# Graph network kernel: adjacency stored by 48 partitions, the first layer begun inside the adjacency stage, attention chains by groups of four blocks and tile sets in pairs

## What was changed

A node's two halves of sources now lie side by side in adj, which has 64 rows of 50 slots a block instead of 128 rows of 26. VectorE's row one-hots of the lower half are shifted by one, so that 50 neighbouring partitions hold all slots; one store takes 48 of them and two more take one each. A piece is loaded by two DMAs of 64 partitions. The order of the pieces is a list now: the first four of chunk 0 are multiplied between octets of the last four blocks, the first four of chunk 1 follow, then the fifth pieces of both. In the attention the exponents and scales of a block are formed for four blocks at once, and the product with the features follows every second set.

```diff
-AHEAD = 3
-FREE = NB - 4
+AHEAD = 4
+FREE = NB - 6
+SLOTS = 2 * NB
+LONG = SLOTS // 16 * 16
+LEAD = 2 * AHEAD
...
 LATE = 2
+GB = 4
...
+ORDER = [(0, c, q) for c in range(2) for q in range(AHEAD)] + [(0, c, AHEAD) for c in range(2)]
+ORDER += [(l, c, q) for l in range(LAYERS) for c in range(NCH) for q in range(NPC) if (l, c) not in ((0, 0), (0, 1))]
...
 def half_stores(h, n):
-    return 64 * len(range(h, n, RH))
+    return 96 * len(range(h, n, RH))
+def group_of(k):
+    return slice(k * GB, min(NB, (k + 1) * GB))
+def ends_group(j):
+    return j % GB == GB - 1 or j == NB - 1
...
     rec_d = dram("rec_d", (P * RW + U, REC), BF16)
-    adj = dram("adj", (NB, P, HIP * P), F32)
+    adj = dram("adj", (NB, U, SLOTS * P), F32)
...
-            am, lg = sb("am", [P, 2, H, U], F32, c), sb("lg", [P, 2, H, U], F32, c)
+            am, lg = sb("am", [P, 3, H, U], F32, c), sb("lg", [P, 2, H, U], F32, c)
...
-            mx, sm = sb("mx", [P, 2, H], F32, c), sb("sm", [P, 3, H], F32, c)
-            fm, fe = sb("fm", [P, 2, 2, H], F32, c), sb("fe", [P, 2, 2, H], F32, c)
+            mx, sm = sb("mx", [P, NB, H], F32, c), sb("sm", [P, NB, H], F32, c)
+            fm, fe = sb("fm", [P, 2, GB, H], F32, c), sb("fe", [P, 2, GB, H], F32, c)
+            den = sb("den", [P, 2, GB, H], F32, c)
...
+        def chunk_bank(n):
+            return bank[5 + n] if n < 2 else bank[n % 2]
+        def place_of(i):
+            return i % AHEAD if i < LEAD else (i - LEAD + AHEAD) % RING
+        def pieces_count(i):
+            return 32 * sum(place_of(k) == place_of(i) for k in range(i + 1))
...
             def load_piece(n):
-                c, q = n // NPC % NCH, n % NPC
-                if n >= RING:
-                    sp.wait_ge(s["pc_used"], n - RING + 1)
+                l, c, q = ORDER[n]
+                if n >= RING or AHEAD <= n < LEAD:
+                    sp.wait_ge(s["pc_used"], (n - RING if n >= LEAD else n - AHEAD) + 1)
                 w = len(blocks_of(c)) * P
-                sp.dma_start(pieces[:, n % RING, :, 0:w], adj[q * PC:(q + 1) * PC, :, c * BANK:c * BANK + w].rearrange("j p n -> p j n"))\
-                    .then_inc(s[f"pc{n % RING}"], 16)
+                for d in range(2):
+                    n0 = d * NB * P + c * BANK
+                    sp.dma_start(pieces[d * U:(d + 1) * U, place_of(n), :, 0:w],
+                                 adj[q * PC:(q + 1) * PC, :, n0:n0 + w].rearrange("j u n -> u j n")).then_inc(s[f"pc{place_of(n)}"], 16)
+            def load_early(k):
+                for h in range(RH):
+                    sp.wait_ge(s[f"adj{h}"], half_stores(h, 2 * PC * (ORDER[k][2] + 1)))
+                load_piece(k)
...
                             load_attr(EPRE // 2 + RE + n)
                         sp.wait_ge(s["oct_sb"], 4 * (n + 1))
                         for c in range(2):
-                            for d in range(2):
-                                r0 = c * U + d * HIP
-                                d0 = d * U + c * HP + hf * HP // 2
-                                sp.dma_start(adj[j, d0:d0 + HP // 2, :].rearrange("d (i n) -> i d n", n=P),
-                                             rows[n % RH][r0:r0 + HIP, :, :, :].rearrange("i o v n -> i (o v) n")).then_inc(s[f"adj{n % RH}"], 16)
+                            u0, r0 = c * HP + hf * HP // 2, c * U + 1
+                            sp.dma_start(adj[j, u0:u0 + HP // 2, 0:LONG * P].rearrange("u (s n) -> s u n", n=P),
+                                         rows[n % RH][r0:r0 + LONG, :, :, :].rearrange("s o v n -> s (o v) n")).then_inc(s[f"adj{n % RH}"], 16)
+                            for k in range(LONG, SLOTS):
+                                sp.dma_start(adj[j, u0:u0 + HP // 2, k * P:(k + 1) * P].rearrange("u (s n) -> s u n", n=P),
+                                             rows[n % RH][r0 + k:r0 + k + 1, :, :, :].rearrange("s o v n -> s (o v) n"))\
+                                    .then_inc(s[f"adj{n % RH}"], 16)
                     if j == FREE:
                         sp.wait_ge(s["elog_sb"], NQ)
                         sp.wait_ge(s["eaT_ps"], NE)
-                        for h in range(RH):
-                            sp.wait_ge(s[f"adj{h}"], half_stores(h, 2 * PC * AHEAD))
-                        for n in range(AHEAD):
-                            load_piece(n)
+                        load_early(0)
+                    if j >= FREE:
+                        load_early(j - FREE + 1)
+                for k in range(NB - FREE + 1, LEAD):
+                    load_early(k)
...
+            def piece(i, ks):
+                l, c, q = ORDER[i]
+                if ks[0] == 0:
+                    pe.wait_ge(s[f"pc{place_of(i)}"], pieces_count(i))
+                w = len(blocks_of(c)) * P
+                for k in ks:
+                    b = q * PC + k
+                    m = pe.matmul(chunk_bank(l * NCH + c)[:, 0:w], (xs, xa, xb)[l][:, b, :], pieces[:, place_of(i), k, 0:w],
+                                  start=(b == 0), stop=(b == NB - 1))
+                if ks[-1] == PC - 1:
+                    m.then_inc(s["pc_used"], 1)
             def adjacency():
                 turn_records(0)
                 turn_records(1)
@@ -706,18 +762,19 @@
                 for j in range(NB):
                     for hf in range(2):
                         n = 2 * j + hf
-                        octet(n, 0)
-                        if q < NS:
-                            logits(q)
-                            q += 1
-                        octet(n, 1)
-                        if q < NS:
-                            logits(q)
-                            q += 1
-                        octet(n, 2)
-                        octet(n, 3)
-                        if hf == 0 and j + 2 < NB:
-                            turn_records(j + 2)
+                        for o in range(4):
+                            octet(n, o)
+                            if o < 2 and q < NS:
+                                logits(q)
+                                q += 1
+                            if o == 3 and hf == 0 and j + 2 < NB:
+                                turn_records(j + 2)
+                            if j >= NB - AHEAD and hf * 4 + o in (1, 3, 4, 5, 6):
+                                i, k = j - (NB - AHEAD), (1, 3, 4, 5, 6).index(hf * 4 + o)
+                                if i == 0 and k == 0:
+                                    pe.wait_ge(s["ld_x"], 48)
+                                    pe.wait_ge(s["eaT_sb"], NE)
+                                piece(i, (k,))
...
             def layers():
-                for l in range(LAYERS):
-                    cur = (xs, xa, xb)[l]
-                    for c in range(NCH):
-                        n = l * NCH + c
...
+                for i in range(AHEAD, len(ORDER)):
+                    l, c, q = ORDER[i]
+                    n = l * NCH + c
+                    if q == 0 and n == 2:
+                        pe.wait_ge(s["oct_sb"], 8 * NB)
+                    if q == 0 and n >= 4:
+                        pe.wait_ge(s["yT_sb"], n - 1)
+                    if l and c == 0 and q == 0:
+                        chunk_turned(l - 1, NCH - 1)
+                        pe.wait_ge(s["xb_sb"], l * NCH)
+                    piece(i, range(PC))
+                    if n == 2 and q < 2:
...
+                        turn_sources()
...
-                        if 1 <= j <= NB and q >= LATE:
-                            product(j - 1, (q - LATE) * NB // (SETS - LATE), (q - LATE + 1) * NB // (SETS - LATE))
+                        if 1 <= j <= NB and q >= LATE and q % 2 == 1:
+                            product(j - 1, (q - 1 - LATE) * NB // (SETS - LATE), (q - LATE + 1) * NB // (SETS - LATE))
...
-                act.wait_ge(s["pc_used"], (n + 1) * NPC)
+                act.wait_ge(s["pc_used"], ends_chunk(n))
...
                     act.wait_ge(s["yt_ps"], n - 1)
-                act.copy(yT[:, n % 2, 0:w], bank[n % 2][:, 0:w]).then_inc(s["yT_sb"], 1)
+                act.copy(yT[:, n % 2, 0:w], chunk_bank(n)[:, 0:w]).then_inc(s["yT_sb"], 1)
...
-                    act.wait_ge(s["scale_sb"], j - 1)
-                act.activation(ex[:, j % 2, :, :], am2[:, j % 2, :, :], ACT.Exp)
-                act.activation(fe[:, j % 2, :, :], fm[:, j % 2, :, :], ACT.Exp).then_inc(s["e_sb"], 1)
+                    act.wait_ge(s["sum_sb"], j - 1)
+                act.activation(ex[:, j % 2, :, :], am2[:, j % 2, :, :], ACT.Exp).then_inc(s["e_sb"], 1)
                 act.drain()
                 m = act.activation(Z16[:, j % 2, 0, :, :], ex[:, j % 2, :, :], ACT.Copy, scale=UP)
                 m.then_inc(s["zhi_sb"], 1)
+                if ends_group(j):
+                    k, n = j // GB, group_of(j // GB).stop - group_of(j // GB).start
+                    act.wait_ge(s["f_sb"], k + 1)
+                    if k:
+                        act.wait_ge(s["scale_sb"], k)
```

(100 more changed lines are left out.)

## The computation

```python
def spmm(x):
    msgs = edge_weight[:, None] * x[dst]
    return segment_sum(msgs, src, num_segments=N)
acc = cur = x
for _ in range(3):
    cur = spmm(cur); acc = acc + cur
x = layernorm(x + acc)
h = (x @ W_node.T).reshape(N, 4, 32); e = (edge_attr @ W_edge.T).reshape(E, 4, 32)
att = sum(concat([h[src], h[dst], e], -1) * a, -1)
att = where(att > 0, att, 0.2 * att)
m = maximum(segment_max(att, dst), 0.0)
ex = exp(att - m[dst])
denom = segment_sum(ex, dst) + (E - deg)[:, None] * exp(-m)
h_prime = segment_sum((ex / denom[dst])[:, :, None] * h[src], dst)
out = layernorm(x + h_prime.reshape(N, 128))
```

## Where the time went without the edit

| | |
|---|---|
| median of 3 runs (lowest to highest) | 1497.89 us (1495.62 to 1499.53) |
| profiled execution: its own time, its span | 1496.82 us, 1495.0 us |
| busy: TensorE, VectorE, ScalarE, GpSimd | 1266.3, 964.7, 643.5, 203.7 us |
| mean granted clock of TensorE | 0.941 |
| adjacency stage, stretch 200 to 250 us: VectorE, TensorE busy, DMA share | 48.97 us, 42.55 us, 0.82 |
| layers, stretch 450 to 500 us: TensorE busy, DMA share | 50.00 us, 1.01 |
| last octet copied out by ScalarE | 370.2 us |
| last 24 stores issued by SyncE | 360.1 to 391.7 us |

### One profiled run, no edit

One profiled execution on the slowest core, in us unless ns is written; L12 is line 12 of the kernel. 1 busy time (PEld: TensorE's weight loads), 2 busy tenths in 40 slices (PEclk: granted clock), 3 DMA queues, 4 the chain that ended last, 5 costly groups with the idle time before them and its releaser, 6 DMA issues.

```text
span 1495.0 us, 48872 instructions
## 1 busy us (share of the span) xinstructions
PE 1266.3 (85%) x21961; PEld 868.7 (58%) x21961; DVE 964.7 (65%) x1386; ACT 643.5 (43%) x1210; POOL 203.7 (14%) x177
## 2 busy tenths in 40 slices
PE   3698888866599999999998899946888888898896
PEld 2366666665244454454445899935666666566564
DVE  7699999997000010000112899979999999989993
ACT  6466666643010000001112000016778777888786
POOL 7411111100000000000000000033333333322000
PEclk9899999989799999999999899977999999999998
DMA  6968888878889599859892577710000000000000
GB/s 214 349 179 215 222 227 213 201 175 230 223 309 387 197 359 343 298 187 387 297 362 65 168 219 223 215 39 13 14 14 14 14 14 14 14 14 10 28 4 26
DMA packets 221549, 250.26 MB, mean 167 GB/s; under 512 B 47163, under 2 KB 150073, under 8 KB 221206
## 3 DMA queue, kind: packets, MB, share of 16 engines
q1 hardware_dynamic: 216454, 236.39, 50.6%
q0 software_dynamic: 4000, 10.54, 2.3%
q10 hardware_dynamic: 880, 0.13, 0.1%
HBM read 197.88 MB, written 49.14 MB: 165 GB/s over the span
## 4 chain that ended last, share of the span: by engine, by line
PE 46%; DVE 26%; DVEq 14%; DMA 5%; issue 4%; ACT 2%; SPq 2%; POOL 1%; ACTq 0%; POOLq 0%
PE banks L770 26%; DVE Lq L1475 6%; DVEq L1457 6%; PE banks L807 5%; DVE L L1306 4%; DVE Hw L1316 4%; PE banks L839 4%; DVEq L1436 4%; PE banks L697 3%; PE banks L850 3%; DVEq L1311 3%; DMA lob<-slp 2%; PE banks L809 1%; SPq L345 1%; PE banks L640 1%
## 5 line engine op out<-in xcount | busy, mean ns | idle before, releaser
L1123 ACT COPY Att<-banks 128x800 f32<-128x800 f32 x400 | 319.2, 831 | 99.4 <-PE banks L839 98.2
L839 PE MATMUL banks<-Hx,Lq 64*128 64x100 f16 x6400 | 220.0, 213 | 68.3 <-DVE Hx L1484 65.8
L839 PEld LDWEIGHTS banks<-Hx,Lq 64*128 64x128 f16 x6400 | 163.0, 97 | 142.4 <-DVE Hx L1484 76.4
L697 PE MATMUL banks<-L,Hw 128*52 128x128 bf16 x4800 | 175.0, 232 | 59.4 <-DVE Hw L1316 58.8
L850 PE MATMUL banks<-Att,xa 128*32 128x128 f32 x5000 | 214.2, 287 | 0.0
L697 PEld LDWEIGHTS banks<-L,Hw 128*52 128x52 bf16 x4800 | 152.3, 112 | 94.5 <-DVE Hw L1316 63.8
L1484 DVE TENSOR_TENSOR Hx<-Hq,wdup 128x3328 f16<-128x3328 f16 x100 | 194.6, 1988 | 3.7
L1005 ACT COPY rows<-banks 116x512 f32<-116x512 f32 x200 | 117.6, 588 | 119.5 <-PE banks L697 114.9
L807 PE MATMUL banks<-Tp,lob 128*128 128x100 bf16 x2418 | 148.5, 208 | 9.4 <-DVE sel L1423 7.0
L770 PE MATMUL banks<-pieces,xs 128*128 128x512 f32 (+1 forms) x350 | 138.4, 555 | 18.4 <-DMA pieces<-adj 17.7
L807 PEld LDWEIGHTS banks<-Tp,lob 128*128 128x128 bf16 x2418 | 144.7, 98 | 13.0 <-issue 5.7
(11 more groups left out here) (179 smaller groups left out, 1260.8 us busy)
## 6 DMA issues: line engine op xcount, KB each, us to landing
pieces<-adj SPq DMA_DIRECT2D x90, 1280.0 KB, 9.4
adj<-rows SPq DMA_DIRECT2D x200, 208.0 KB
lob<-slp SPq DMA_DIRECT2D x26, 992.0 KB, 5.9
ea<-in_edge_attr SPq DMA_DIRECT2D x25, 512.0 KB, 5.5
ea<-in_edge_attr SPq DMA_DIRECT2D x13, 480.0 KB
ea<-in_edge_attr SPq DMA_DIRECT2D x12, 448.0 KB
hib<-slp SPq DMA_DIRECT2D x78, 64.0 KB, 4.4
pieces<-adj SPq DMA_DIRECT2D x15, 320.0 KB, 3.2
```

The lines of the kernel that those rows point to most:

```text
L697: mm = pe.matmul(bank[m % 2][c * U:c * U + 2 * HIP, v * P:(v + 1) * P], Hw[n % 2][:, pp, k, :, :].rearrange("p d i -> p (d i)"), L[n % LB] ...
L839: m = pe.matmul(bank[i % 3 * 2 + d][:, v * H * NB:(v + 1) * H * NB].rearrange("p (h i) -> p h i", h=H), Lq[n % 2][rows, pp, :], Hx[n % 2][ ...
L1123: m = act.copy(o, banks[:, i2:i2 + 2, 0:4 * H * NB].rearrange("p d (q i) -> p d i q", q=4))
```

## A guess before measuring

VectorE was taken to bound the adjacency stage and the attention, with TensorE kept full in the layers. 1498 less 29 for the early start and 26 for the attention gave 1443 us, range 1424 to 1470.

## Timing with the edit

The kernel now needs 15.9% more time.

The changed kernel takes 1736.56 us (median of 4 runs, 1731.07 to 1747.02) against 1498.71 us before: a ratio of 1.159, 95% interval 1.1525 to 1.1658. It is 238 us slower; 1443 us was forecast.

The account below looks back on a forecast made before the run.

Parts of the forecast that it names:

- five more early loads of 1.28 MB: Adjacency stage: added loads, set against the more even load that stores of 48 partitions should give the DMA engines.
- keep TensorE full: Layers: from TensorE's restart after the adjacency stage on, the layers keep it full, taken from the kernel before.
- the way to slower: Adjacency stage: single-partition stores fall on one DMA engine, stretching it by 80 us to about 1520 us; chance of slower 0.05.
- The gain from starting the layer early: End of adjacency stage: restart at 394 us instead of 401, 97 pieces left instead of 102; together about 29 us.
- stores of 48 partitions load the engines more evenly: Adjacency stage: 48 partitions instead of 26 should load sixteen DMA engines more evenly than the 0.76 share; no separate time.
- The attention term: Attention: VectorE bounds it; regrouping chains gives 25 x 2.2 - 7 x 2.0 = 41 us, counted as 26 us.
- worked out 2.2: Attention, per block: 1.72 us of scale chain and 0.6 of exponent chain, of which an estimated 0.1 stays.
- the estimated 2.0: Attention: us paid once per group of blocks for the regrouped chains, seven times.
- Pairing the sets: Attention: the product with the features after every second set, counted as nothing.

Follow-up runs that it names:

- both edits: The changed kernel with one load of 128 partitions a piece and without the one-partition stores: 1449.82 us, ratio to before 0.966.

## Afterwards

### Why the prediction was wrong

**The main cause, 168 us: each load of a piece was split into two DMAs of 64 partitions.** The prediction counted the loads by bytes only ("five more early loads of 1.28 MB") and took from the kernel before that from the restart on the layers keep TensorE full. That step failed: TensorE waited 160.5 us for pieces after the last octet. With 64 partitions to a DMA the rate fell from 387 to 209 GB/s. A full piece of 1.31 million bytes then takes 6.3 us to load and 4.4 us to multiply, and what had been bound by TensorE became bound by DMA. With one DMA of 128 partitions, from the same rows of the same matrix, the kernel took 1568.1 us instead of 1736.6, and the layers 437 us instead of 610, with 20.7 us of such waits left. With two DMAs of 128 partitions each, in a kernel that also leaves out the one-partition stores told of below, it took 1454.9 us, against 1449.8 with one: the number of DMAs is not what counts. What is left is their form: 64 partitions at a time, with DRAM rows 25.6 KB apart, against 128 with rows 12.8 KB apart. That it is the partitions and not the step in DRAM was not tested by itself. The two halves did not run side by side at full rate together; the rate stayed at 209 GB/s throughout. The Trainium skill, on the page SBUF — State Buffer, section "Door 1: The DMA port swizzle (why `[64,N]` ≈ `[32,N]`)", says that partitions 0 to 63 reach only eight of the sixteen DMA ports and the other half the rest. By that rule the trace agrees: 209 of 387 GB/s. The Trainium skill's page DMA: Bandwidth & Descriptors advises under "Rules for kernel authors" against two transfers to disjoint halves, since they serialize; the 209 GB/s of both queued together bear it out here. The warning sign lay in the profile before: a piece of 1.31 MB each 4.4 us is 298 GB/s, out of the 387 that the loads reached. There was room for a rate a fifth lower, and none for half of it.

**The second cause, 115 us: four stores of one partition for each half block.** The prediction named them as the way to slower, but with another mechanism (all packets on one DMA engine) and a chance of 5%. Without them, their two slots left out, the kernel took 1621.2 us and the adjacency stage 303 us instead of 397. Of the 115 us, 94.4 lie in that stage and 22.0 behind it, as SyncE issued its last store 26.5 us after the last octet instead of 0.9 us. What they cost is SyncE's queue: a pair of them, 16 KB, held it 3.0 to 3.6 us, one of 48 partitions and 384 KB beside them only about 0.5. Within a pair one store took 0.5 to 0.6 us and the other 2.4 to 3.0, so it is not that each is slow to issue. The page of the profile counts 51,043 packets under 512 bytes with them and 47,843 without: 3,200 for 200 stores, sixteen each. That speaks for sixteen engines sharing each store, not for one; it is read from counts, as no view shows the engines apart. Six stores of 48 partitions for each half block left the stage at 302 us, so it is their shape and not their number. What the slow one of each pair waits for stayed open. The price forecast for this way, 80 us more in the stage, was close to the 94.4 measured there.

**The gain from starting the layer early was right in sum, by two misses that cancel.** The prediction put 29 us on it: a restart of TensorE at 394 us instead of 401, with eight of the 105 pieces done instead of three. With the two costs taken away the last product of the layers stands at 786.7 us instead of 817.0, so 30.3 us came. But TensorE restarts at 385 us, 9 us earlier than forecast, after 3.5 us of waiting, and with six pieces done: four multiplied inside the stage and two more, not four, in the drain of the stores. The two missing pieces cost 2 x 4.4 = 8.8 us, as much as the early restart gives.

**That stores of 48 partitions load the engines more evenly gained no time here.** With both costs taken away SyncE waited 87 us for work between 100 and 300 us, where before it had waited 16. But that room comes from having two stores a half block instead of four: with six stores of 48 partitions it waited 22 us. The DMA share was 0.81 at 214 GB/s before, 0.79 at 215 with two wide stores and 0.82 at 217 with six, and VectorE was busy 196 of the 200 us in all three. How many engines share a store can be read from the small packets: 47,163 before, 46,164 with both edits, 999 fewer. 200 stores on 13 engines and 100 stores on 16 would differ by 1,000 (2,600 against 1,600). The Trainium skill's page DMA: Bandwidth & Descriptors, section "Why a DMA increments its semaphore by 16 and not by 1", says that the engines used are the largest number up to 16 that divides the slowest dimension, leaving out those of size one, on both sides. By that, 26 partitions give 13 and 48 give 16, in line with the counts.

**The attention term was right in size.** 26 us were counted for grouping the chains of small operations, each on four numbers a partition, over four blocks; the stage fell by 29.2 us in the changed kernel and by 21 to 27 in the other kernels with the same code. Most blocks without a group's end take 16.6 us on VectorE (as from 1402.75 to 1419.35) where most took 18.4 before, 1.8 us less; the prediction had worked out 2.2, and a few blocks of before did take 18.8. The timeline of VectorE at a group's end in the changed kernel shows what is paid once in four blocks:

```profile
1427.58 0.17 DVE L1504 TENSOR_SCALAR fm<-mx 128x16 f32<-128x16 f32 x1
1427.82 0.74 DVE L1506 TENSOR_TENSOR fm<-mx,fm 128x16 f32<-128x16 f32 x1
...
1437.17 0.17 DVE L1526 TENSOR_TENSOR den<-fe,miss 128x16 f32<-128x16 f32 x1
...
1438.09 0.18 DVE L1533 SCALAR_TENSOR_TENSOR scale<-den,fe 128x16 f32<-128x16 f32 x1
1438.45 2.29 DVE L1545 TENSOR_TENSOR Lq<-iota_lo,lhd 128x4096 f16<-128x4096 bf16 x1 [0.18 <-issue]
```

1.1 us (1427.58 to 1428.68, where the next work starts) and 1.3 us, 2.4 us instead of the estimated 2.0, for a block in four. By these figures 25 x 1.8 - 7 x 2.4 = 28 us. Most operations on 16 numbers a partition cost what those on 4 had cost (0.16 to 0.18 us). Pairing the sets, that is, multiplying with the features after every second set, was counted as nothing. With the product after every set again the stage took 486.0 us at a granted clock of 0.95; the kernels that pair took 479 to 483 us at 0.93 or 0.94, and 485 to 488 at 0.91. So a few of the 29.2 us may be the pairing's; one run doesn't settle it.

**The sum.** With both costs removed the kernel takes 1449.8 us, 50 us under the 1500.1 of before in the same session; 55 were forecast for the whole change. That kernel leaves out two of 50 slots and has rows in another order, so the 50 us are what the terms of gain are worth together, and no finished kernel has shown them. The step that failed is the silence on the form of the transfers: loads and stores were priced by bytes and by balance, and neither by the form of each DMA. The loads' form cost 168 us and the stores' 115.

### What to carry to other kernels

When a layout is turned to make one side of a transfer better, write down for both sides how many partitions each DMA spans and how many there are, before counting bytes. A load that was split by partitions into 0 to 63 and 64 to 127 ran at about half rate here even with both halves queued together; split by the free dimension it kept its rate. Work out, too, what rate the consumer needs (here 298 GB/s), as that tells how much slower a load may become. A remainder of one or two partitions is best avoided altogether, as its few kilobytes can cost the issuing queue more than the body does, and a queue that already spends 4.0 of each 7.0 us on stores, beside its loads, has no room for it.

### What the runs showed of the hardware

- 2 KB packets in DMAs of 64 partitions (DRAM rows 25.6 KB apart) ran at 209 GB/s at a DMA share of 1.06, those in DMAs of 128 partitions (rows 12.8 or 13.3 KB apart) at 387 GB/s at a share of about 1.0. A full DMA share does not tell a full rate.
- The issue of a DMA from SyncE took 0.4 to 0.6 us in many cases, with any of the forms seen here, and 0.7 to 3 us in the others. Which ones are slow differs: in the kernel before, four stores of 26 partitions in a row took 0.42, 0.44, 1.17 and 1.87 us; in the changed kernel, of 95 one-partition stores told apart between 100 and 300 us, 44 took under 0.7 us and 46 over 2, and all 47 wide stores under 0.7; with both edits, two wide stores in a row took 1.73 and 1.55 us. The bytes do not order these; what does is not known.
- Between 325 and 350 us TensorE's granted clock was 1.00, the 2.4 GHz level throughout, in the kernel with both edits, where pieces between the octets kept it busy for 23.7 of 25 us. Before, with the octets alone and 17.1 us busy, it was 0.81, part of the time at the 1.2 GHz level. The 25 us ahead of that, with no pieces in either kernel, had 0.93 and 0.85.
